# A two-layer transformer with slot attention and experts: weights prepared inside the main schedule, and the slot attention's input and output turned by crossbar transfers

### What does this kernel compute?

```python
# x: 64 sequences of 128 ids; rows of 256 numbers
h = emb[x] + pos[:T]
for l in range(2):                      # token layers
    q, k, v = h @ wq[l], h @ wk[l], h @ wv[l]
    attn = softmax(where(causal, q @ k.T / sqrt(256), -inf))
    h = layer_norm(h + attn @ v @ wo[l], ga[l], ba[l])
    h = layer_norm(h + relu(h @ wup[l] + bup[l]) @ wdown[l] + bdown[l], gm[l], bm[l])
# slot attention: 4 heads, 64 slots, a gated scan over the tokens
n = rmsnorm(layernorm(h), norm_weight)
q, k, v = swish(n @ w_q.T), swish(n @ w_k.T), swish(n @ w_v.T)
f = log_sigmoid(n @ w_f.T) / 16;  s = 1 - exp(f)
o = gsa_scan(q, k, v, s, f)             # decaying state, softmax over slots
h = h + rmsnorm(swish(o), gnorm_weight) @ w_o.T
# 8 experts, two for each token, and a shared one of double width
h = h + experts(layernorm(h), top2(softmax(n @ router_w))) + shared(layernorm(h))
```

### What was edited?

Two things are changed. The block of weight preparation goes: its steps become rows of the table (weight_rows), run once, with the first use of each weight waiting for it; the raw weights of layer 0 lie over buffers of layer 1 and those of layer 1 and of the slot attention over buffers of the slot attention, and they are loaded in that order, the second lot after the layer 0 weights have been split. The expert weights are loaded, split and stored one third of an expert at a time through one buffer, spaced over the groups. And in the slot attention, XS and O are split into halves from SBUF, and the pairs are turned by DMA, two transfers each; the pair of XS lies over TQ[1] (the tanh of k) and that of O over PPT (the turned probabilities), so gx/A waits for k/D of the group before, and gp/A for the transfers of O of the group before.

```diff
-    row("norm/D", .85, ["nroot/G"], ["gx/P"])
-    row("gx/P", .45, ["norm/D"])
-    row("gx/A", .62, ["gx/P"], ["q/P", "k/P", "fv0/P", "fv1/P"])
+    row("norm/D", .85, ["nroot/G"], ["gx/D"])
+    row("gx/A", .62, ["norm/D"], ["gx/S", "k/D"])
     row("gx/D", .74, ["gx/A"])
+    row("gx/S", 3.0, ["gx/D"], ["q/P", "k/P", "fv0/P", "fv1/P"])
     for n in "qk":
-        row(n + "/P", 1.35, ["gx/D"])
+        row(n + "/P", 1.35, ["gx/S"])
...
-    row("ot/P", .45, ["osw/D"])
-    row("ot/A", .62, ["ot/P"], ["w/P"])
+    row("ot/A", .62, ["osw/D"], ["ot/S"])
     row("ot/D", .74, ["ot/A"])
+    row("ot/S", 3.0, ["ot/D"], ["w/P"])
     row("root/G", 1.25, ["ssq/A"], ["res./D"])
-    row("w/P", 1.35, ["ot/D"])
+    row("w/P", 1.35, ["ot/S"])
     row("res./D", 1.0, ["w/P", "root/G"], ["fnorm/D", "keep_h/S"])
...
+def weight_rows():
+
+    rows = [("lx/L", 5.0, []), ("ids/D", 1.5, ["lx/L"]), ("ids/P", .3, ["ids/D"]), ("idx/D", .3, ["ids/P"]),
+            ("lc/L", 9.0, ["lq.0/L"]), ("nws/D", 1.2, ["lc/L"])]
+    for l in range(2):
+        prev = ("lx/L", "wd.0/A")[l]
+        rows += [(f"lq.{l}/L", 6.0, [prev]), (f"lu.{l}/L", 5.0, [f"lq.{l}/L"]), (f"ld.{l}/L", 5.0, [f"lu.{l}/L"])]
+        rows += [(f"wt{w}.{l}/P", .55, [f"lq.{l}/L"]) for w in range(3)]
+        rows += [(f"wt{w}.{l}/A", .62, [f"wt{w}.{l}/P"]) for w in range(3)]
+        rows += [(f"mm0.{l}/P", 1.8, [f"wt0.{l}/A", f"wt1.{l}/A"]), (f"mm1.{l}/P", 1.8, [f"wt2.{l}/A"])]
+        for w in range(2):
+            rows += [(f"mm{w}.{l}/A", .62, [f"mm{w}.{l}/P"]), (f"mm{w}.{l}/D", .72, [f"mm{w}.{l}/A"])]
+        for n in "ud":
+            rows += [(f"w{n}.{l}/A", 1.95, [f"l{n}.{l}/L"]), (f"w{n}.{l}/D", 2.3, [f"w{n}.{l}/A"])]
+    rows.append(("la/L", 6.0, ["ld.1/L"]))
+    for n in range(5):
+        rows += [(f"at{n}/P", .55, ["la/L"]), (f"at{n}/A", .9, [f"at{n}/P", "nws/D"]), (f"at{n}/D", .9, [f"at{n}/A"])]
+    return [(*r, []) for r in rows]
 
 
 OPENS = {"score/P": ["A0", "A1"], "vs/P": ["B0", "B1"], "decay/P": ["D"], "router/P": ["rl"], "rank/P": ["rk"]}
 OPENS |= {f"{n}.{l}/P": [f"{n}.{l}"] for l in range(2) for n in ("t", "v", "sc", "pt", "z", "y", "up0", "up1", "up2", "up3")}
...
+ONCE = {"ews/S": ("o1.0/A", "kw2/S"), "tab0/D": ("rank/D",), "gather.0/G": ("idx/D",), "o1.1/A": tuple(f"at{n}/P" for n in range(5)),
+        "q/P": ("at0/D",), "k/P": ("at1/D",), "fv0/P": ("at2/D", "at3/D"), "w/P": ("at4/D",)}
+for l in range(2):
+    ONCE |= {f"t.{l}/P": (f"mm0.{l}/D",), f"v.{l}/P": (f"mm1.{l}/D",), f"up0.{l}/P": (f"wu.{l}/D",), f"dn0.{l}/P": (f"wd.{l}/D",)}
...
+        TQ_SLOT = [cut() for _ in range(2)]
+        TQ = [feat(a) for a in TQ_SLOT]
+        XSP = TQ_SLOT[1].bitcast(F16).rearrange("p (j a d) -> p j a d", j=G, a=2)
...
+        PPT_SLOT = cut()
+        PPT = feat(PPT_SLOT)
+        OP = PPT_SLOT.bitcast(F16).rearrange("p (j a d) -> p j a d", j=G, a=2)
...
+        STAGE = cut()
+        EW = cut().bitcast(F16).rearrange("p (a k d) -> p a k d", a=2, k=KB)
...
+                def turn_slot(g):
+                    if g:
+                        for name in ("q", "k", "fv0", "fv1"):
+                            sp.wait_ge(*filled(g - 1, name))
+                    sp.wait_ge(zl_ready, g + 1)
+                    for j in range(G):
+                        sp.dma_start(ZG[:, :, :, j * P:(j + 1) * P].rearrange("p a k t -> p (a k) t"),
+                                     XSP[:, j].rearrange("p a d -> p (a d)"), transpose=True).then_inc(zt_ready, 16)
+
+                def turn_o(g):
+                    if g:
+                        sp.wait_ge(*filled(g - 1, "w"))
+                    sp.wait_ge(ol_ready, g + 1)
+                    for j in range(G):
+                        sp.dma_start(ZO[:, :, :, j * P:(j + 1) * P].rearrange("p a k t -> p (a k) t"),
+                                     OP[:, j].rearrange("p a d -> p (a d)"), transpose=True).then_inc(ot_ready, 16)
...
+                def load_third(n):
+                    e, kind = divmod(n, 3)
+                    w, ws = ((gate_w, sg_w), (up_w, su_w), (down_w, sd_w))[kind]
+                    c = slice((e - NE) * D, (e - NE + 1) * D)
+                    src = w[e] if e < NE else ws[:, c] if kind < 2 else ws[c, :]
+                    if n:
+                        sp.wait_ge(stage_low, n)
+                    sp.dma_start(STAGE.rearrange("p (k d) -> p k d", k=KB),
+                                 src.rearrange("(k p) d -> p k d", p=P)).then_inc(stage_full, 16)
+
+                def keep_third(n):
+                    e, kind = divmod(n, 3)
+                    sp.wait_ge(stage_low, n + 1)
+                    sp.dma_start(wtab[e * P:(e + 1) * P, kind * 2 * KB * D:(kind + 1) * 2 * KB * D],
+                                 EW.rearrange("p a k d -> p (a k d)")).then_inc(wt_stored, 16)
+
...
-                        past(g - 1, "q", "k", "fv0", "fv1")
-                        high(g, n, ZG[:, 0], zh_ready)
+                        if g:
+                            act.wait_ge(*taken(g - 1, "k"))
+                        act.wait_ge(xs_ready, g + 1)
+                        act.activation(XSP[:, :, 0], XS, ACT.Copy).then_inc(zh_ready, 1)
                     elif stem == "ot":
-                        past(g - 1, "w")
-                        high(g, n, ZO[:, 0], oh_ready)
+                        after(ot_ready, 16 * G * g)
+                        act.wait_ge(os_ready, g + 1)
+                        act.activation(OP[:, :, 0], O, ACT.Copy).then_inc(oh_ready, 1)
                     elif stem in ("q", "k"):
...
-                        low(g, n, ZG)
+                        dve.tensor_tensor(XSP[:, :, 1], XS, XSP[:, :, 0], ALU.subtract).then_inc(zl_ready, 1)
                     elif stem == "ot":
                         dve.wait_ge(oh_ready, g + 1)
-                        low(g, n, ZO)
+                        dve.tensor_tensor(OP[:, :, 1], O, OP[:, :, 0], ALU.subtract).then_inc(ol_ready, 1)
                     elif stem in ("q", "k"):
...
-                    if stem == "gx":
-                        pe.wait_ge(xs_ready, g + 1)
-                        turn(g, XS, n)
-                    elif stem in ("q", "k"):
```

More of the change, by code:

```diff
@@ L126, in slot_rows @@
     row("gp/P", .45, ["pp/D"])
-    row("gp/A", .62, ["gp/P"], ["vs/P"])
+    row("gp/A", .62, ["gp/P"], ["vs/P", "ot/S"])
     row("vs/P", 1.1, ["gp/A", "st/A"])
@@ L132, in slot_rows @@
     row("o/P", 1.85, ["B0/D", "B1/D"])
-    row("o/D", .72, ["o/P", "zsum/D"], ["ot/P", "ssq/A"])
+    row("o/D", .72, ["o/P", "zsum/D"], ["ot/D", "ssq/A"])
     row("otanh/A", .66, ["o/D"], ["osw/D"])
@@ L190 @@
 OPENS |= {f"dn0.{l}/P": [f"dn.{l}"] for l in range(2)}
-OPENS |= {f"{n}/P": [n] for n in ("gx", "q", "k", "fv0", "fv1", "st", "gz", "gp", "o", "ot", "w")}
+OPENS |= {f"{n}/P": [n] for n in ("q", "k", "fv0", "fv1", "st", "gz", "gp", "o", "w")}
 OPENS |= {f"{n}{b}/P": [f"{n}{b}"] for b in range(2) for n in ("eg", "eu")} | {"ed0/P": ["ey"]}
@@ L220, in schedule @@
     end, todo = {}, dict.fromkeys(us, 0)
-    clock = dict.fromkeys("PADGSL", 0.0)
+    clock = dict.fromkeys("PADGSLM", 0.0)
     since, held, bank = [0.0] * banks, [False] * banks, {}
@@ L236, in begin @@
                 t = max(t, end[n, g - c] + HOP[n[-1]])
-        if g == 0 and at in ONCE:
-            n, c = ONCE[at][0], groups[ONCE[at][0]] - 1
+        for n in ONCE.get(at, ()) if g == 0 else ():
+            c = groups[n] - 1
             if (n, c) not in end:
@@ L250, in turn_of @@
     def turn_of(at, g):
-        if at[:2] in ("sl", "st") and at[2] in "012" or at[:3] in ("arr", "kee") and at[4] in "wve":
-            return 12.0 * g - 120.0
+        if at[:2] in ("sl", "st", "kw") and at[2] in "012" or at[-1] == "M":
+            return PACE * 2.0 * g
         return 1e4 + g if at[0] == "e" and "." not in at else PACE * g - rest[at]
@@ L386, in build @@
         SLOT = 512
-        NSLOT = 66
+        NSLOT = 68
         arena = sb("arena", [P, NSLOT * SLOT])
@@ L438, in build, with raw @@
         ZO, XP = (pair(cut(), KB) for _ in range(2))
[L441 to L446, removed]
+        STAGE = cut()
+        EW = cut().bitcast(F16).rearrange("p (a k d) -> p a k d", a=2, k=KB)
+        assert taken_slots[0] <= NSLOT
+        def raw(n):
+            return cut(n).rearrange("p (w k d) -> p w k d", w=n, k=KB)
+        QKVO, RUP, RDN, WT = ([None] * NL for _ in range(4))
+        for l in range(NL):
+            taken_slots[0] = (first_layer, second_layer)[l]
+            QKVO[l] = raw(4)
+            RUP[l], RDN[l] = cut(4), cut(4)
+            WT[l] = raw(3)
+            assert taken_slots[0] <= (second_layer, late)[l]
+        ATT = raw(5)
+        assert taken_slots[0] <= late
+        ids = arena[0:SEQS, late * SLOT:late * SLOT + 3 * P].rearrange("p (a t) -> p a t", a=3)
+        xi, xf, xneg = ids[:, 0].bitcast(I32), ids[:, 1], ids[:, 2]
         taken_slots[0] = 0
@@ L457, in build @@
         TAB = [cut(2) for _ in range(2)]
```

(109 more changed lines are left out.)

347 lines of the change are left out of this document (140 added, 207 removed).

### Where does the old version spend its time?

One profiled execution on the slowest core, in us unless ns is written; L12 is line 12 of the kernel. 1 busy time (PEld: TensorE's weight loads), 2 busy tenths in 40 slices (PEclk: granted clock), 3 DMA queues, 4 the chain that ended last, 5 costly groups with the idle time before them and its releaser, 6 DMA issues.

```text
span 2236.8 us, 52352 instructions
## 1 busy us (share of the span) xinstructions
PE 2095.8 (94%) x18981; PEld 1818.4 (81%) x18981; DVE 1749.4 (78%) x4027; ACT 1434.8 (64%) x3251; POOL 1302.1 (58%) x1577
## 2 busy tenths in 40 slices
PE   3489999999999999999999999998897999999998
PEld 2378888888888888888888888887786888898887
DVE  3476678998889988899889898887787666665787
ACT  3377877677776777776777767766532555454565
POOL 0366556666566665666666666554313666664775
PEclk7699999999999999999999999999898999999999
DMA  6661023232232322323323323243255565744776
GB/s 181 187 176 29 16 72 82 81 119 86 87 85 81 113 92 86 86 81 101 104 77 90 86 79 121 70 121 132 100 167 174 177 205 170 231 121 119 219 218 183
DMA packets 240318, 268.92 MB, mean 120 GB/s; under 512 B 127296, under 2 KB 168192, under 8 KB 240064
## 3 DMA queue, kind: packets, MB, share of 16 engines
q1 hardware_dynamic: 203184, 183.06, 27.1%
q0 software_dynamic: 32400, 81.06, 12.6%
q10 hardware_dynamic: 4480, 1.46, 0.4%
HBM read 137.55 MB, written 138.15 MB: 123 GB/s over the span
## 4 chain that ended last, share of the span: by engine, by line
PE 35%; DVE 10%; DMA 7%; issue 6%; POOL 3%; ACT 2%; SPq 0%; DVEq 0%; POOLq 0%; ACTq 0%
PE bank L1225 12%; PE bank L907 7%; DMA xs_by_expert<-arena,SIDX 4%; PE bank L957 4%; PE bank L1313 3%; PE bank L1382 2%; DMA arena<-xs_by_expert,ridx 2%; PE bank L1359 2%; POOL xs_by_expert L1700 2%; DVE arena L1795 1%; PE bank L1292 1%; PE bank L916 1%; DMA arena<-x_pairs 1%; DVE arena L1746 1%; PE bank L1430 1%
## 5 line engine op out<-in xcount | busy, mean ns | idle before, releaser
L1527 ACT ACTIVATE arena<-bank,bupc 128x256 f32<-128x256 f32 (+1 forms) x1024 | 403.9, 523 | 27.9 <-PE bank L1225 27.6
L1225 PE MATMUL bank<-arena,Wup 128*128 128x256 f16 x3072 | 375.6, 274 | 10.7 <-DVE arena L1832 5.6
L1313 PE MATMUL bank<-Wdn,arena 128*128 128x256 f16 x3072 | 366.8, 273 | 3.0 <-DVE arena L1795 2.9
L1225 PEld LDWEIGHTS bank<-arena,Wup 128*128 128x128 f16 x3072 | 297.3, 98 | 59.5 <-issue 12.5
L1313 PEld LDWEIGHTS bank<-Wdn,arena 128*128 128x128 f16 x3072 | 297.6, 98 | 38.9 <-DVE arena L1795 4.2
L907 PE MATMUL bank<-arena 128*128 128x256 f16 x2760 | 321.9, 274 | 5.3 <-DMA arena<-x_pairs 4.3
L907 PEld LDWEIGHTS bank<-arena 128*128 128x128 f16 x2760 | 269.7, 98 | 39.5 <-DMA arena<-x_pairs 6.6
L1652 POOL TENSOR_TENSOR arena<-arena,gb 128x512 f32<-128x512 f32 x128 | 167.8, 1318 | 194.2 <-ACT arena L1470 193.4
L1795 DVE TENSOR_TENSOR arena<-arena 128x512 f16<-128x512 f32 x256 | 248.5, 976 | 19.6 <-ACT arena L1527 17.9
L1700 POOL DMA_INDIRECT xs_by_expert<-arena,SIDX x128 | 126.9, 991 | 166.4 <-issue 131.3
L1662 POOL DMA_INDIRECT arena<-in_L_tok_emb,idx x64 | 66.9, 1045 | 205.0 <-DVE arena L1759 142.1
(11 more groups left out here) (226 smaller groups left out, 4695.8 us busy)
## 6 DMA issues: line engine op xcount, KB each, us to landing
xs_by_expert<-zero SPq DMA_DIRECT2D x32, 2048.0 KB, 9.4
y_by_slot<-arena SPq DMA_DIRECT2D x71, 256.0 KB, 2.4
h_rows<-arena SPq DMA_DIRECT2D x32, 256.0 KB, 2.5
x_pairs<-arena SPq DMA_DIRECT2D x32, 256.0 KB, 2.0
arena<-x_pairs SPq DMA_DIRECT2D x32, 256.0 KB, 4.6
arena<-h_rows SPq DMA_DIRECT2D x32, 256.0 KB, 5.0
out<-arena SPq DMA_DIRECT2D x32, 256.0 KB, 2.8
expert_weights<-arena SPq DMA_DIRECT2D x10, 768.0 KB, 4.6
```

The lines of the kernel that those rows point to most:

```text
L1225: i = pe.matmul(dst, lhs, rhs, start=(n == 0), stop=(n == len(pairs) - 1))
L1313: i = pe.matmul(ps(g, n)[:, j * D:(j + 1) * D], xa[:, k, j * P:(j + 1) * P], wa[:, k], start=q + j + k + p == 0, stop=q == 3 and j == G - ...
L1527: i = act.activation(dst[:, m], ps(g, n)[:, m * GT:(m + 1) * GT], ACT.Relu, scale=IWS, bias=bupc[:, l, 2 * q + m:2 * q + m + 1])
```

### How long did it take before?

| what | before |
|---|---|
| median of the runs | 2238.52 us (2236.17 to 2246.99) |
| profiled execution, its time | 2238.86 us |
| its span | 2236.8 us |
| PE busy | 2095.8 us (94%) |
| DVE busy | 1749.4 us (78%) |
| ACT busy | 1434.8 us (64%) |
| POOL busy | 1302.1 us (58%) |
| last instruction of the weight preparation starts | 54.65 us |
| first transposes of the layer 0 matrices start, on their landing | 13.24 us |
| first product of the first token layer starts | 73.55 us |
| HBM | 123 GB/s over the span |

### Faster or slower?

Faster: a run takes 1.4% less time than it did.

The changed kernel took 2210.7 us (2206.2 to 2216.6, 4 runs) against 2242.2 us for the kernel before (4 runs; the median of the first three of them was 2238.5): ratio 0.9862, 95% interval 0.9825 to 0.9899, about 31 us gained.

The account below looks back on a forecast made before the run. The prediction took TensorE, busy 395.8 of 400 us, to set the pace through the 32 groups. From 2238.5 us it took 34 us for the turns and 35 us for the preparation, giving 2169 us, range 2145 to 2205 us.

Parts of the forecast that it names:

- 34 us for the slot attention's turns: Loop of 32 groups: eight float32 transposes a group leave TensorE, 36.6 us, less a little for new waits: 34 us gained.
- 35 us for the weight preparation: Front of the kernel: the preparation block costs the first 55 us; moving it into the schedule gains 35 us net.
- The base: Whole kernel: the time of the kernel before, 2238.5 us, from which the two gains were taken.
- what comes off TensorE in the loop comes off the time: Through the 32 groups: TensorE, busy 395.8 of 400 us, sets the pace, so work taken off it shortens the time.
- The price of a turn: Slot attention in each group: one transpose costs TensorE 0.143 us, so eight in 32 groups cost 36.6 us.
- the longer way through two transfers: Slot chain of each group: transfers land in about 2.5 us; a few microseconds more are covered by other groups.
- a first product 43 us earlier less 8: Front: first product at 30 us in place of 73.5; moved work and layer 1's wait give some back, 35 us net.
- The other side: Synchronous queue in the loop: TensorE waits 2.5 us a group for late transfers, 80 us lost, about 2250 us; slower 0.03.

### Why was the prediction wrong?

I predicted 2169 us (2145 to 2205), and 2210.7 us was measured. The sum took two terms off 2238.5 us: 34 us for the slot attention's turns moved from TensorE to transfers, and 35 us for the weight preparation moved into the schedule. The first was worth nothing as the kernel stood; the second brought 29.5 us. The base was low as well, by 3.7 us: with the fourth run the median of the kernel before is 2242.2 us.

**The main cause: the loop was held by a circle that did not shorten, the single buffer XN behind the scatter.** The step that failed is that what comes off TensorE in the loop comes off the time: I took 34 us for eight transposes a group, because TensorE was 99% busy there. With the turns alone moved to crossbar transfers the kernel took 2238.4 us, as much as before (ratio 1.0004): TensorE was busy 23.2 us less and idle 20.5 us more. Nor did the turns bring anything on top of the preparation: that moved alone took 2207.8 us, with the turns 2210.7. The circle goes round once in each of the 32 groups: the scatter of the normalised rows lands, VectorE may write the next ones, TensorE comes to the router's product, VectorE ranks the experts, and the next scatter is issued. VectorE stands at the last normalisation of a group, which writes the one buffer XN, until the scatter of the group before has read it: from 400 to 1200 us 33.3 us in 17 groups before, 58.6 us with the turns alone, 50.7 us after the whole change. What VectorE does behind it comes late, and TensorE, which keeps a fixed order and eight banks, waits for it (18.0 us in the same stretch with the turns alone, 11.5 us after the whole change). With a second XN, and the order untouched, the turns alone took 2200.0 us, and the whole change in the order that had suffered most 2192.7 us in place of 2294.0. Here are two such normalisations of the changed kernel, with the wait in brackets:

```profile
903.40 0.73 DVE L1776 TENSOR_SCALAR arena<-arena,mv_f,rstd_f 128x256 f32<-128x256 f32 x2 [3.23 <-DMA xs_by_expert<-arena,SIDX]
949.78 0.73 DVE L1776 TENSOR_SCALAR arena<-arena,mv_f,rstd_f 128x256 f32<-128x256 f32 x2 [2.94 <-DMA xs_by_expert<-arena,SIDX]
```

They are 46.4 us apart. As a mean over twelve groups (the 8th to the 20th) a group took 47.1 us before, 47.0 with the turns alone and 46.5 after the whole change. With a second buffer the kernel before stayed at 47.1 us, and the one with the turns moved came down to 45.6. So both limits were about equally long before the change, and the work taken off one of them could show only when the other was lifted. The circle could be read before the run: the chain of waits held the scatter's landing with 4% of the span and came back to it every 46.7 us. I read the busy share and did not follow the chain.

This is shown for the turns by themselves. The changed kernel in its own order was not run with a second buffer, so what the buffer would give it is not shown. With its table at 2.0 us, the second buffer took the 19 groups from the 5th to the 24th from 958.4 to 886.7 us, no less than the changed kernel needs with one buffer (886.6): TensorE then waits 13.6 us, between 400 and 1200 us, for VectorE to split a bank of turned rows.

**The price of a turn held in the loop, but not at its ends.** I put a transpose at 0.143 us of TensorE's time. Between the 5th and the 24th group, with a second buffer, moving the turns took 22.6 us of busy time away for 152 transposes, 0.15 us each, and the time of the stretch fell from 891.7 to 865.2 us, 1.4 us a group. I had carried the gain to all 32 groups and taken the longer way through two transfers for covered. Outside the stretch nothing was won, still with two buffers: up to the fifth group the turns cost 2.1 us, and behind the 24th, in the last groups and the expert tiles, 8.2 us, where TensorE idled 57.1 us in place of 42.9. So the whole kernel gained 17.4 us (2217.4 to 2200.0), half of the 34. In the full change, with one buffer, the front cost more: up to the fifth group it took 485.6 us, and with only the preparation moved 478.0. What holds the front and the last groups was not isolated.

**The order is part of it.** The program that fixes the order of the instructions from a table of durations books a scatter at 6.0 us. In the changed kernel the first of its four parts is issued at 892.8 us and the normalisation can start at 903.4, 10.6 us later. With the new rows the wait is 3.0 us a group in place of 2.0. That the short entry is what makes one order better than another is my reading and is not shown, since the entry of 6.0 us was never changed. What is shown is that the order matters: with the entry for the turning of the slot attention's input at 5.0 us in place of 3.0, and no work changed, the full change took 2179.4 us; at 2.0, 2294.0 us, with 5.6 us of that wait a group. I had counted the change of order as nothing. What an order does beyond this wait stays open: with only the turns moved, the entry of 5.0 us took the wait for the scatter away too and gave 2226.3 us, with TensorE waiting in other places.

The Trainium skill says in Perfetto Trace Analysis, Optimization Strategy, that the same gap repeating on the engine that should be saturated can mean that there isn't enough memory for the next tile, by its number of buffers. These traces agree: with the turns alone moved TensorE's wait for VectorE came back in each of 17 groups, 18.0 us in all between 400 and 1200 us, and with a second buffer its waits there were 1.7 us. The same page of the Trainium skill, Identifying the Most-Contended Engine, warns that the busy share of matmuls is not a good measure of how close TensorE is to its roofline. No run here measures the roofline; but taking the same 256 transposes off TensorE lowered its busy time by 23.2 us with one buffer XN and by 27.2 us with two, so busy time was no exact measure of the work either.

**The preparation: the mechanism was right, the size somewhat too large.** I took 35 us, from a first product 43 us earlier less 8. Moved alone it brought 29.5 us (2207.8 us). In the changed kernel the first product came at 34.3 us in place of 73.5, 39 us earlier, but the second group's came only 31 us earlier (60.3 for 91.8). What I missed is that ScalarE issues the second lot of weight loads itself and stands still in the chain for 8.5 us. With those loads issued by the synchronous queue that product came at 52.4 us, and the kernel took 2188.6 us. That is 18 us less by the ratios. Of the 21.8 us that its span is shorter, 10.5 had come by the fifth group; why the rest came in the last groups and the expert tiles stays open.

**The other side.** I had feared that TensorE would wait 2.5 us a group for late transfers on the synchronous queue. In the changed kernel they landed in 2.4 us in the loop, and TensorE waited for none of them between 400 and 1200 us. The wait that did grow was for a transfer that the change does not touch.

### What carries over to other kernels?

When an engine is 99% busy, look whether the chain of waits also goes round once an iteration through something else, such as a single buffer that a slow scatter reads. Work taken off the engine then turns into idle time until that buffer is doubled. A gain per group that the loop does give need not be there in the first and the last groups. And where a program fixes the order from a table of durations, an edit of the table is a change of its own: run it with the same work and another order, or the two can't be told apart.

### What did the runs show that I had not expected?

A number in a table that no instruction reads, 2.0, 3.0 or 5.0 us, moved the same work between 2294.0, 2210.7 and 2179.4 us. The table's own forecast did not rank them: its idle of TensorE over the loop was 101, 133 and 84 us, and the one of 101 was the slowest by far. Nor was it idle time alone: from the 5th to the 24th group TensorE was busy 888.8 us with 2.0 and 869.4 us with 3.0 for the same work, at a granted clock of 0.97 and 1.00.

Issuing eleven loads took ScalarE from 42.1 to 52.7 us, about 1 us each, and that on the way of the second group.
